# Ten looked-up fields in phases of two groups, with the top layer turned round

**Trace summary.** How to read it: one execution, slowest core, us unless ns; L and a number is a source line. 1 busy time by engine, 2 the same in 40 slices (tenths; PEclk the granted TensorE clock), 3 DMA queues, 4 the chain that set the end, 5 groups by cost and what they waited for, 6 DMA issues and landing times.

```text
span 363.8 us, 6281 instructions
## 1 busy us (share of the span) xinstructions
PE 347.9 (96%) x2216; PEld 256.4 (70%) x2216; DVE 257.9 (71%) x662; ACT 245.9 (68%) x245; POOL 267.8 (74%) x286
## 2 busy tenths in 40 slices
PE   6876899999999999999999999999999999999995
PEld 5554476677777777776777777777777777777795
DVE  7893657676886688668866886688668866874651
ACT  3963957985887588758875887588759775977000
POOL 7777777777777777777777777777777777777750
PEclk9999899999999999999999999999999999999955
DMA  7998958829942992399329932992389343233330
GB/s 210 139 333 187 233 106 247 243 26 202 327 50 25 250 302 25 26 240 308 28 27 259 289 29 25 271 278 27 26 262 288 28 57 27 25 27 28 25 24 2
DMA packets 63547, 50.34 MB, mean 138 GB/s; under 512 B 20380, under 2 KB 59164, under 8 KB 63516
## 3 DMA queue, kind: packets, MB, share of 16 engines
q1 hardware_dynamic: 50618, 40.30, 38.3%
q0 software_dynamic: 8704, 8.93, 23.0%
q10 hardware_dynamic: 4194, 0.70, 1.1%
HBM read 49.76 MB, written 0.16 MB: 137 GB/s over the span
## 4 chain that ended last, share of the span: by engine, by line
POOL 70%; issue 22%; PE 4%; DVE 2%; DMA 1%; POOLq 0%; ACT 0%; ACTq 0%
POOL emb L384 70%; PE last_ps L833 3%; PE hidden_ps L867 1%; DMA emb<-in_L_rec_tables,row_index 1%; PE last_ps L867 0%; POOLq L112 0%; DVE part_f L501 0%; DVE w_bd L491 0%; DVE embT L659 0%; DVE picked_sum L649 0%; DVE picked L643 0%; ACT result L472 0%; DVE table_end L492 0%; DVE logits L743 0%; DVE wrap L741 0%
## 5 line engine op out<-in xcount | busy, mean ns | idle before, releaser
L384 POOL DMA_INDIRECT emb<-in_L_rec_tables,row_index x272 | 264.4, 972 | 83.8 <-issue 82.6
L412 ACT ACTIVATE onehot<-key,bias 128x2048 fp32r<-128x2048 int16 (+1 forms) x111 | 216.7, 1954 | 46.3 <-PE looked_ps L810 40.1
L810 PE MATMUL looked_ps<-onehot,parts 128*128 128x512 f32 x864 | 230.8, 409 | 7.1 <-DVE parts L632 6.1
L810 PEld LDWEIGHTS looked_ps<-onehot,parts 128*128 128x128 f32 x864 | 153.7, 188 | 56.1 <-issue 18.8
L606 DVE STREAM_TRANSPOSE tableT<-table 128x512 f32<-128x512 f32 x108 | 75.8, 703 | 0.3
L792 PE MATMUL projected_ps<-tableT,w_bd 128*64 128x128 f32 x864 | 70.9, 285 | 1.1 <-DVE tableT L606 1.1
L792 PEld LDWEIGHTS projected_ps<-tableT,w_bd 128*64 128x64 f32 x864 | 45.0, 136 | 34.0 <-issue 26.0
L632 DVE TENSOR_TENSOR parts<-diff,parts 128x128 fp32r<-128x128 f32 x99 | 28.4, 287 | 35.0 <-ACT parts L439 34.5
L611 DVE STREAM_TRANSPOSE own<-projected_ps 128x128 f32<-128x128 f32 x108 | 32.2, 299 | 27.3 <-PE projected_ps L792 25.9
L439 ACT ACTIVATE parts<-diff 128x128 fp32r<-128x128 f32 x99 | 29.5, 298 | 22.4 <-DVE diff L617 21.3
L617 DVE TENSOR_TENSOR diff<-own 128x128 f32<-128x128 f32 x99 | 29.2, 295 | 3.1
(11 more groups left out here) (101 smaller groups left out, 94.2 us busy)
## 6 DMA issues: line engine op xcount, KB each, us to landing
table<-in_L_rec_tables SPq DMA_DIRECT2D x8, 3072.0 KB
h_bc<-digits_dram SPq DMA_DIRECT2D x9, 512.0 KB
emb<-in_L_rec_tables,row_index POOLq DMA_INDIRECT x272, 3.6
row_bc<-digits_dram SPq DMA_DIRECT2D x7, 512.0 KB
e_bc<-digits_dram SPq DMA_DIRECT2D x18, 128.0 KB
table<-in_L_rec_tables SPq DMA_DIRECT2D x1, 1536.0 KB
table<-in_L_rec_tables SPq DMA_DIRECT2D x1, 1024.0 KB, 7.4
table<-in_L_rec_tables SPq DMA_DIRECT2D x1, 512.0 KB
```

The costliest lines, as they stand in the source:

```text
L384: pool.indirect_dma_start(out=emb[:, tg % BUFFERS, f, t4 * D:(t4 + 1) * D], out_offset=None, in_=rows_v, in_offset=bass.IndirectOffsetOnAx ...
L412: act.activation(onehot[:, j % SLOTS, cols], key[:, s % 2, cols], ACT.Sigmoid, bias=bias[:, g:g + 1], scale=-STEEP).then_inc(made, 1)
L810: last = pe.matmul(looked_ps[q][:, :], parts[:, j % SLOTS, part, :], onehot[:, j % SLOTS, q * BANK:(q + 1) * BANK], start=g == 0 and part ...
```

**Starting point.**

| What | us |
|---|---|
| Time, median of 3 (lowest to highest) | 367.22 (366.74 to 367.32) |
| The profiled execution's own time | 365.66 |
| Its span in the profile | 363.8 |
| PE busy | 347.9 |
| DVE busy | 257.9 |
| ACT busy | 245.9 |
| POOL busy | 267.8 |
| PE, last group of a field: look-up L822 and projection L786, nine fields together | 6.6 and 5.7 |
| PE, picked rows added at the end, L867, both tiles | 4.7 and 2.1 |

**Task.**

```python
B, F, D, DENSE, CARD = (2048, 26, 64, 13, 12500)
H_BOT, H_TOP = (8, 16)
dense_out = jnp.maximum(dense_x @ w1 + b1, 0.0) @ w2 + b2
emb = jax.vmap(lambda t, idx: t[idx], in_axes=(0, 1), out_axes=1)(tables, sparse_x)
interaction = jnp.concatenate([emb.reshape(B, -1), dense_out], axis=1)
logits = jnp.maximum(interaction @ tw1 + tb1, 0.0) @ tw2 + tb2
return jax.nn.sigmoid(logits)
```

**Modification.** One field moves from gathering to looking up (ten and 16, so 256 gathers and 32 chunks). Two groups make one phase: table turn, projection, difference, high and low part act on 256 columns instead of 128. The hidden units are kept turned, units by samples, in one bank, in two halves of 64 partitions ("sides"), and the chunks' turned rows are the moving operand. Each field's picked rows are added by TensorE to `hidden_ps`, a bank of 512 samples at a time, in the second phase of the next field; the sums on VectorE are removed. The head becomes a sum of the two sides on VectorE, a Relu on ScalarE, a matmul with tw2, and a Sigmoid, in two halves.

```diff
-    LOOKED_UP = 9
+    LOOKED_UP = 10
-    TURNED = 5
+    TURNED = 4
+    PAIR = 2
+    PAIRED = WHOLE // PAIR
+    FIELD_PHASES = PAIRED + 1
+    PHASES = LOOKED_UP * FIELD_PHASES
-    TURNED_TABLES = 3
+    TURNED_TABLES = 2
...
 def project(...)
-                    turned = tableT[:, j % TURNED_TABLES, :].rearrange("p (d b n) -> p d b n", d=DBLKS, b=GROUP_BLOCKS)
+                    turned = tableT[:, m % TURNED_TABLES, :].rearrange("p (d g b n) -> p d b g n", d=DBLKS, g=PAIR, b=GROUP_BLOCKS)
                     for d in range(DBLKS):
                         for b in range(GROUP_BLOCKS):
-                            last = pe.matmul(projected_ps[j % 2][b * UNITS:(b + 1) * UNITS, 0:P],
-                                             w_bd[:, (GATHERED + s) * DBLKS + d, :], turned[:, d, b, :],
+                            last = pe.matmul(projected_ps[m % 2][b * UNITS:(b + 1) * UNITS, 0:PAIR * P],
+                                             w_bd[:, (GATHERED + s) * DBLKS + d, :], turned[:, d, b, :, :],
                                              start=d == 0, stop=d == DBLKS - 1)
...
-            def add_chunk(n):
+            def add_chunk(n, closing):
-                for e, f in enumerate(PAIRS[pair]):
-                    for d in range(DBLKS):
-                        last = pe.matmul(hidden(tg), embT[:, n % TURNED, d, e, :], w_bd[:, f * DBLKS + d, :], start=False,
+                for d in range(DBLKS):
+                    for k, f in enumerate(PAIRS[pair]):
+                        last = pe.matmul(hidden(k, slice(tg * P, (tg + 1) * P)), w_bd[:, f * DBLKS + d, :],
+                                         embT[:, n % TURNED, d, k, :], start=False,
...
-            def add_picked(n):
+            def add_picked(s, n):
                 q = ORDER[n]
-                pe.wait_ge(picked_summed, (LOOKED_UP - 2) * BANKS + n + 1)
-                for tg in range(TGS):
-                    last = pe.matmul(hidden(tg)[:, q * H_TOP:(q + 1) * H_TOP], picked_sum[:, q * BANK + tg * P:q * BANK + (tg + 1) * P],
-                                     add_h[:, :], start=False,
+                pe.wait_ge(picked_ready, s * BANKS + n + 1)
+                pe.matmul(hidden(n % SIDES if s < LOOKED_UP - 1 else 0, slice(0, BANK)), add_h[:, q, :],
+                          picked[:, q * BANK:(q + 1) * BANK], start=False, stop=s == LOOKED_UP - 1 and n == BANKS - 1)\
+                  .then_inc(picked_added, 1)
+
+            def weigh(n):
+                pe.wait_ge(active_ready, n + 1)
+                pe.matmul(logits_ps[n][0:QS, END_COLS[n]], tw2_bd[:, :], active[:, END_COLS[n]], start=True, stop=True)
...
+                if i == PICKED_PHASE and m > FIELD_PHASES:
+                    for n in range(BANKS):
+                        add_picked(m // FIELD_PHASES - 1, n)
...
-            def sum_picked(s, n):
-                cols = slice(ORDER[n] * BANK, (ORDER[n] + 1) * BANK)
-                dve.wait_ge(picked_ready, s * BANKS + n + 1)
-                dve.tensor_tensor(picked_sum[:, cols], picked_sum[:, cols], picked[:, cols], ALU.add)\
-                   .then_inc(picked_summed, 1)
```

More of the change, by code:

```diff
@@ L70, in embedding_mlp_kernel @@
     LEAD = 2
-    SLOTS = LEAD + 1
-    TURNED_TABLES = 3
+    PART_SLOTS = LEAD + 1
+    SLOTS = 3
+    TURNED_TABLES = 2
     STEEP = 1024.0
@@ L76, in embedding_mlp_kernel @@
     assert GROUP_ROWS == 1024 and BLOCK == 512 and P < REST <= H * SUB
[L77 to L94, removed]
@@ L95, in embedding_mlp_kernel @@
-    assert taken == HELD[TURNED_BEFORE]
+    assert WHOLE == PAIRED * PAIR and GATHERED % SIDES == 0 and BLOCKS == WHOLE * GROUP_BLOCKS and T4 * SUB == P and LOOKED_UP >= 3
+    DENSE_PHASE = 2
+    SIDE_CLOSED = PHASES - 2
+    FIRST_PHASE, PHASE, LAST_PHASE, ADD, ISSUED, GATHER, LANDS = 13.5, 4.9, 1.9, 0.45, 4.3, 1.272, 4.3
+    chunks_of_phase, taken, time = [], 0, FIRST_PHASE
+    for m in range(PHASES):
+        s, i = divmod(m, FIELD_PHASES)
+        here = []
+        while taken < len(CHUNKS) and DENSE_PHASE + 3 < m < SIDE_CLOSED and 0 < i < PAIRED and                 len(here) < (2 if s == LOOKED_UP - 1 else 1):
+            tg, pair = CHUNKS[taken]
+            last_gather = (tg * T4 + T4 - 1) * GATHERED + PAIRS[pair][-1] + 1
+            if time < ISSUED + GATHER * last_gather + LANDS:
+                break
+            here.append(taken)
+            taken += 1
+        chunks_of_phase.append(here)
+        time += (PHASE if i < PAIRED else LAST_PHASE) + ADD * len(here)
@@ L97, in columns, with step_of, pairs, first_step @@
+    HELD = range(taken, len(CHUNKS))
+    assert chunks_of_phase[SIDE_CLOSED - 1]
+    HELD_TURNED = [HELD[0:2], HELD[2:TURNED]]
+    def step_of(whole):
+        return whole // WHOLE * GROUPS + whole % WHOLE
+    def pairs(m):
+        return m // FIELD_PHASES * PAIRED + min(m % FIELD_PHASES + 1, PAIRED)
+    def first_step(m):
+        return m // FIELD_PHASES * GROUPS + PAIR * (m % FIELD_PHASES)
     def columns(j):
         return j // GROUPS * WHOLE + min(j % GROUPS + 1, WHOLE)
-    def differences(j):
-        return columns(j) - j // GROUPS - 1
@@ L163, in embedding_mlp_kernel @@
         picked = sb("picked", [P, B])
+        denseT = picked[:, 0:TILES * SUB]
+        bottomT = picked[0:QS * H_BOT, TILES * SUB:2 * TILES * SUB]
         def of_digits(n):
@@ L256, in embedding_mlp_kernel @@
         bottom_ready = sem("bottom_ready")
+        add_h_zeroed = sem("add_h_zeroed")
         add_h_ready = sem("add_h_ready")
-        others_ready = sem("others_ready")
+        tw2_zeroed = sem("tw2_zeroed")
+        own_zeroed = sem("own_zeroed")
+        second_taken = sem("second_taken")
+        picked_added = sem("picked_added")
+        held_summed = sem("held_summed")
+        sides_summed = sem("sides_summed")
+        active_ready = sem("active_ready")
         logits_ready = sem("logits_ready")
@@ L265, in embedding_mlp_kernel @@
         RUN_UP = 54
[L266 to L270, removed]
+        STORE_PHASE = 1
+        ROWS_PHASE = 2
+        PICKED_PHASE = 1
+        LAST_COLUMNS_PHASE = 3
+        KEY_PHASES = (4, 5)
         DENSE_WEIGHTS = 4 + 4 + 4
+        HEAD_WEIGHTS = QS + 1
         def fill(n):
@@ L337, in _ @@
                              tw1_v[:, 0:GATHERED * DBLKS, :]).then_inc(weights_gathered, DMA)
[L338 to L341, removed]
+            sp.wait_ge(tw2_zeroed, 1)
+            for q in range(QS):
+                sp.dma_start(tw2_bd[q * H_TOP:(q + 1) * H_TOP, q:q + 1], tw2).then_inc(head_weights, DMA)
+            sp.dma_start(tb2_sb[:, :], tb2.rearrange("(p o) -> p o", p=1).to_broadcast([QS, 1])).then_inc(head_weights, DMA)
             for s in range(2, LOOKED_UP):
@@ L352, in _ @@
             load_ends(LOOKED_UP - 1)
[L353 to L357, removed]
+            sp.wait_ge(result_ready, 2)
+            sp.dma_start(out_v, result[:, :]).then_inc(stored, DMA)
+            sp.wait_ge(stored, DMA)
         @block.gpsimd
@@ L425, in high, with make_onehot @@
[L425 to L432, removed]
+            def make_onehot(w):
+                j = step_of(w)
+                if w % WHOLE == 0:
+                    act.wait_ge(key_ready, (w // WHOLE + 1) * BANKS)
+                if w >= SLOTS:
+                    act.wait_ge(bank_done, (step_of(w - SLOTS) + 1) * BANKS)
+                columns_of(j, slice(0, B), onehot_ready)
@@ L434, in high @@
                     return
[L435 to L439, removed]
+                act.wait_ge(diff_ready, pairs(m))
+                act.activation(parts[:, m % PART_SLOTS, 0, :], diff[:, pairs(m) % 2, :], ACT.Copy).then_inc(high_ready, 1)
             act.wait_ge(bias_ready, 1)
@@ L451, in _ @@
                     high(0)
+            make_onehot(1)
             high(1)
[L453 to L458, removed]
+            for m in range(PHASES):
+                s, i = divmod(m + 1, FIELD_PHASES)
+                made = [s * WHOLE + PAIR * i + k for k in range(PAIR)] if m + 1 < PHASES and i < PAIRED else []
+                if made:
+                    make_onehot(made[0])
+                if m + LEAD < PHASES:
+                    high(m + LEAD)
+                for w in made[1:]:
+                    make_onehot(w)
+                if m == STORE_PHASE:
                     act.wait_ge(digits_turned, 1)
@@ L461, in _, with active_units, results @@
                                   digitsT[:, :].rearrange("p (k j) -> p k j", j=SUB)).then_inc(digits_stored, DMA)
-                if j == ROWS_STEP:
+                if m == ROWS_PHASE:
                     act.wait_ge(digits_stored, DMA)
                     load_digits(act, 1, 0, row_bc[:, :, :].bitcast(f16), rows_loaded)
-                if j == DENSE_STEP + 3:
+                if m == DENSE_PHASE + 2:
                     act.wait_ge(bottom_in_psum, 1)
-                    act.wait_ge(dense_weights, fill(DENSE_WEIGHTS))
```

(244 more changed lines are left out.)

136 lines of the change are left out of this document (63 added, 73 removed).

**Effect.** Change in run time: +9.9%.

The kernel after takes 403.37 us (median of 4, 402.06 to 405.16), against 367.09 for the kernel before on the same chip (366.74 to 367.32). The ratio is 1.0993, with an interval of 1.0945 to 1.104. The profiled execution took 404.04 us, its span is 402.0.

A forecast was written before the change was run, and what follows sets the result against it. The prediction took TensorE to bound the kernel. Its terms, +26 tenth field, -3 projections, -22 chunks, +15 adding picked rows, +2 head and -3 tail, summed to +15: 382 us, range 368 to 393.

The forecast's parts named there:

- the first: In the body, TensorE is busy for all of a 34 us stretch at full clock, so its work moves the end.
- The tenth field: On TensorE, twelve more look-ups of 2.04 us and about 1.4 us for a thirteenth group: +26 us.
- added picks: On TensorE, adding picked rows takes 2.1 us a field, nine times, and 3.4 for the last, against 7 now: +15.
- shorter chunks: On TensorE, added chunks cost 41 us together now; turned round, 32 remain at 0.58 us each: -22.
- new tail: At the kernel's end, fewer half-clock matmuls give back 3 us.
- Projecting and looking up two groups: On TensorE, 60 projections of 1.0 us replace 108 of 0.58: -3 us; each look-up takes 2.04 us.
- the old adding: Adding of picked rows in the kernel before, put at 7 us and set against the new adding.
- head and clock: At the end, the longer head adds 2 us and fewer half-clock matmuls give back 3.
- taking the sums off VectorE: VectorE has room, so removing its sums of picked rows gives nothing directly.
- strongest way to a faster kernel: On TensorE, column groups overlap wholly and the tail shrinks by 10 us: about 360 us; chance of faster 0.13.

**Why the prediction was wrong.**

The forecast was 382 us, 368 to 393, slower; 403.4 was measured. Slower was right, the range was not.

**Main cause of what was missed.** A wait at each of nine changes of field, made by the order of the work on two other engines. At a field's end VectorE does four picks (it selects the looked-up rows of each bank, 2.7 us) ahead of the next difference. ScalarE makes the high part, a rounded copy, from that difference, and only then the step matrix with which TensorE looks up next, though the matrix doesn't depend on either. TensorE stands for 2.0 us, 18.0 in all, and in six of nine cases the clock falls to its lower level behind that, 9.0 us more. With the difference moved ahead of the picks, and nothing else, the kernel took 376.4 us; with both matrices ahead of the high part, and nothing else, 375.0. So 27 to 28 us of the 36 us lost are that order, and both of these times lie inside the range that was forecast.

**The step that failed** is the first: TensorE is busy throughout the body before, "so what it gains or loses there moves the end". That was a fact about the kernel before, and the sum took it over to a kernel in which the lead of one engine over the next had changed. Before, a step matrix was made two groups ahead of its use and in front of the high part that could be blocked. After, one of the two matrices of a phase is queued behind it. The code of the new kernel had this order; no term of the sum asked what it waits for, so the wait (2.0 us, nine times) and the lower clock behind it (9.0 us) were put at nothing. With 32 filler matmuls on TensorE in each wait, and the order left as it was, the kernel took 395.5 us, 7.9 less: the slow look-ups came from standing still.

**The terms.** The tenth field, added picks, shorter chunks and new tail came to +15 us. With the order mended 9 to 11 us are left against the kernel before in the same rounds (365.8 us). So the sum of TensorE's work was right to about 6 us, in part by luck, since errors of both signs offset each other.
- Projecting and looking up two groups was put at 1.0 + 4.08 us and takes 4.90 in most of the 60 phases, 0.2 less, some 11 us in all. Against that, the sixteen look-ups behind a change of field take 4.3 to 4.5 us and not 3.96 with the difference moved ahead of the picks, nine times, some 3 us.
- Adding picked rows was put at 2.1 us a field. It takes 1.8 in the trace, and 1.7 when it is left out (376.4 to 361.1 us over nine fields). Its four matmuls alternate between two halves of the columns; one alone takes 0.86 from start to start at the kernel's end, so two run side by side almost wholly. The Trainium skill, "TensorE: Matmul & The Clock Gate", Part 3: Packing small matmuls, says that matmuls in separate column groups run concurrently; the trace agrees, with 1.8 us for four.
- A turned chunk was put at 0.58 us and takes 0.54. Those of the kernel before, apart from the last nine, were put too high: 27 at 1.04 us, 28 us. Three of the 27 hold one field only and most of the others took 0.93, so the 27 took about 25 us from start to start, and the term was some 3 us too large.
- The end was no term of its own: the forecast spread it over the held chunks, the old adding and a net -1 us for head and clock. By the two timelines it fell from 23.8 to 12.4 us, from the start of the last group's look-up to the end of the span.

With these sizes about 6 us would be left over the kernel before and not 9 to 11; the remaining 3 to 5 us are not placed.

**The rest.** That taking the sums off VectorE gives nothing directly was tested by no run alone; its busy time fell from 257.9 to 233.3 us while the kernel became slower. The forecast's strongest way to a faster kernel asked for projections of 0.8 us, an adding under 1.7 and an end 10 us shorter. The end came true (11.4) and the adding nearly (1.7 to 1.8), but a projection takes 0.9 to 1.0, nearer to the 1.0 of the forecast. With the order mended, the kernel is 2.5 to 2.8% slower than before, so the direction was not luck: the tenth field and the adding cost more than the chunks and the end give back.

**What to carry to other kernels.**

When work is regrouped into bigger phases, write down for each engine what stands ahead of the instruction that the bounding engine needs next, and whether it depends on it; here one instruction queued behind a blocked one cost 27 us. A full engine in the trace of before isn't a promise for after: first ask where its feed can now come late, and then add up its work. A wait that returns at each repetition is worth looking for by its count (nine waits of 2.0 us, nine changes of field), as that names the place.

**What the runs showed of the hardware.**

A wait of 2.0 us on a TensorE that was busy throughout before it was followed by a lower granted clock in six of nine cases (0.56 in the stretch behind one of them); a busy filler in the same place kept it at 1.00 nine times out of nine. The Trainium skill, "TensorE: Matmul & The Clock Gate", What's actually happening, says that "the default state is throttled, and activity releases the throttle"; the two runs agree, with 3.50 us for eight look-ups behind an idle wait and 2.10 behind a filled one. So the waits here cost half as much again as they lasted: 27 us for 18.
